# A three-block transformer pass on eight cores: one load queue in order of use, score products ahead of the maxima, and plain fp32 in place of split products

**Profile.** The page is one execution under the profiler, slowest core; times in us unless marked ns, Lnnn a source line. Parts: engine busy times, 40 slices in busy tenths (PEclk is TensorE's granted clock), DMA queues, the critical chain, the costliest instruction groups (busy, mean ns, idle before and its releaser), DMA issues.

```text
span 117.2 us, 1726 instructions; the slowest of 8 cores (111.9 to 117.2 us)
## 1 busy us (share of the span) xinstructions
PE 92.7 (79%) x637; PEld 74.3 (63%) x637; DVE 70.4 (60%) x176; ACT 57.3 (49%) x117; POOL 34.4 (29%) x53
## 2 busy tenths in 40 slices
PE   6809999798799605996996399579999597959980
PEld 2204587565466404785995399279998496629980
DVE  6432268653857306543899962635878745874862
ACT  4304454766261933604779882515763227426810
POOL 6519903465500072543072242000005500120000
PEclk9995899999999995599999959976999999999999
DMA  3989899995000000509506995000000000000002
GB/s 79 151 195 295 224 300 313 313 298 185 6 0 6 3 0 0 134 1 188 124 6 93 244 244 134 0 0 0 0 6 0 3 0 0 0 0 6 3 0 90
DMA packets 7065, 10.67 MB, mean 91 GB/s; under 512 B 784, under 2 KB 5136, under 8 KB 7056
## 3 DMA queue, kind: packets, MB, share of 16 engines
q1 hardware_dynamic: 4848, 6.60, 18.4%
q0 software_dynamic: 1920, 3.41, 14.1%
q10 hardware_dynamic: 288, 0.54, 3.1%
HBM read 7.93 MB, written 0.26 MB: 70 GB/s over the span
## 4 chain that ended last, share of the span: by engine, by line
PE 57%; DVE 14%; DMA 11%; ACT 9%; issue 4%; POOL 3%; SPq 0%; DVEq 0%
PE bank L788 41%; DMA wproj_lo<-in_wproj 6%; DMA x_in<-in_x 5%; PE bank L868 3%; PE bank L879 3%; POOL wfc_lo L241 2%; DVE hn L614 2%; PE bank L799 2%; ACT mid_lo L345 2%; DVE bnst L608 1%; DVE y L723 1%; PE bank L804 1%; PE bank L794 1%; PE bank L859 1%; PE bank L854 1%
## 5 line engine op out<-in xcount | busy, mean ns | idle before, releaser
L220 POOL TENSOR_TENSOR rstd<-mv,neg_half 128x1 f32<-128x1 f32 x8 | 5.1, 640 | 29.6 <-DVE mv L610 29.6
L551 DVE TENSOR_REDUCE m<-bank 128x2 f32<-128x512 f32 (+1 forms) x12 | 8.2, 689 | 4.4 <-PE bank L854 4.2
L794 PE MATMUL bank<-zeros_b 128*128 128x512 bf16 x25 | 9.2, 511 | 1.0 <-DVE zeros_b L493 1.0
L799 PE MATMUL bank<-ident,hn 128*128 128x128 f32 x10 | 2.3, 316 | 9.2 <-DVE hn L614 5.9
L351 ACT ACTIVATE probs<-bank 128x512 f32<-128x512 f32 x12 | 6.8, 597 | 5.5 <-PE bank L868 5.4
L241 POOL TENSOR_TENSOR wfc_lo<-wfc_raw,wfc_hi 128x512 fp32r<-128x512 f32 x4 | 5.0, 1267 | 13.8 <-ACT wfc_hi L341 13.8
L711 DVE SCALAR_TENSOR_TENSOR probs<-bank,columns,probs 128x256 f32<-128x256 f32 x12 | 5.8, 484 | 5.4 <-ACT probs L457 3.3
L457 ACT ACTIVATE probs<-bank,columns 128x256 f32<-128x256 f32 x12 | 5.7, 474 | 6.5 <-PE bank L788 6.3
L799 PEld LDWEIGHTS bank<-ident,hn 128*128 128x128 f32 x10 | 1.3, 153 | 10.9 <-DVE hn L614 6.6
L788 PE MATMUL bank<-in_hi,wfc_hi 128*128 128x256 f32 x24 | 6.2, 287 | 1.9 <-issue 1.0
L788 PE MATMUL bank<-wproj_hi,mid_hi 128*128 128x256 f32 x16 | 5.0, 329 | 2.8 <-DMA wproj_lo<-in_wproj 2.8
(11 more groups left out here) (230 smaller groups left out, 292.8 us busy)
## 6 DMA issues: line engine op xcount, KB each, us to landing
wfc_raw<-in_wfc SPq DMA_DIRECT2D x1, 1024.0 KB, 13.2
wproj_raw<-in_wproj SPq DMA_DIRECT2D x1, 1024.0 KB, 16.0
wproj_lo<-in_wproj POOLq DMA_DIRECT2D x2, 512.0 KB, 7.0
gate_raw<-in_gate_w SPq DMA_DIRECT2D x1, 768.0 KB, 15.6
up_raw<-in_up_w SPq DMA_DIRECT2D x1, 768.0 KB, 16.8
down_raw<-in_down_w SPq DMA_DIRECT2D x1, 768.0 KB, 13.9
gate_raw<-gate_lift POOLq DMA_DIRECT2D x2, 384.0 KB, 4.2
up_raw<-up_lift POOLq DMA_DIRECT2D x2, 384.0 KB, 6.5
```

The source lines that it names most:

```text
L220: pool.tensor_tensor(dst, src, neg_half[:, 0:dst.shape[1]], ALU.pow).then_inc(E(ok), 1)
L551: dve.reduce_max(dst, src, axis=AX_X).then_inc(E("max"), 1)
L794: pe.matmul(banks[b][:, :], zeros_b[:, :], zeros_b[:, :].unsqueeze(1).broadcast_to([P, 4, P]), start=True, stop=True)
L799: ins = pe.transpose(banks[b][:, c0 + P * k:c0 + P * k + P], src[:, tile(k)], ident[:, :])
```

**Timings so far.**

| | us |
|---|---|
| median of 3 runs | 120.17 (118.94 to 120.68) |
| the profiled execution | 118.9 |
| its span, slowest core (core 6) | 117.2 |
| spans of the other cores | 111.9 to 116.4 |

**Task.**

```
x = x + attn_a(ln(x))     # LayerNorm, 16 heads of 16 with one shared key and value head, causal, softmax;
                          # then LayerNorm, gelu(h @ wfc + bfc) @ wproj + bproj, both with their residuals
x = x + ffn(ln(x))        # down(silu(gate(x)) * up(x)), weights rounded to 8-bit floats, a scale a column
x = x + attn_b(ln(x))     # one head of 256, full softmax, q, k, v and output with biases
x = x + ffn(ln(x))        # the same weights as the first ffn
```

**Patch.** Loads: ScalarE's two loads move to SyncE's queue, columns behind x and rows behind wfc; wo, gate, wqkb, up, wproj, down follow in this order. y moves from GpSimd to VectorE. In the first attention the score tiles are issued further ahead, the turned maxima go in smaller groups to ScalarE and VectorE (turned_maxima), and copies of finished rows stand behind the last maximum. wfc_low(2) stands earlier on GpSimd, chunk 3 is VectorE's. The wo products of the first half stand behind the last value products; turn_weights(1) and the products of the biases with wqk (z, shift) move back, the latter to the end of the first ffn. wproj's products and the second attention take plain fp32 operands, with no parts; the query constant is a column that is taken off the negated maximum and added back, and no longer part of the scores. The last tile of down is one plain product of `full` in both ffns. The lifts of gate, up and down stand in one block on VectorE. Cut to its core:

```diff
-            for name, src in (("wkv", wkv), ("wq", wq), ("wo", wo), ("wfc", wfc), ("wqkb", w_qk_t), ("wproj", wproj),
-                              ("gate", gate_w), ("up", up_w), ("down", down_w), ("wvb", w_v), ("wout", w_out_t)):
+            load("columns", col_table[:, :], columns)
+            for name, src in (("wkv", wkv), ("wq", wq), ("wfc", wfc)):
+                load(name, raw[name][:, :, :], tiles(src))
+            load("rows", row_table[:, :], rows.partition_broadcast(P))
+            for name, src in (("wo", wo), ("gate", gate_w), ("wqkb", w_qk_t), ("up", up_w), ("wproj", wproj),
+                              ("down", down_w), ("wvb", w_v), ("wout", w_out_t)):
                 load(name, raw[name][:, :, :], tiles(src))
...
             wfc_low(1)
+            clear_later_keys(0)
+            clear_later_keys(1)
+            wfc_low(2)
...
-            wfc_low(2)
-            wfc_low(3)
...
             variance_power(2, 0)
-            drop_grid("gate", 0)
-            proj_low(0)
             variance_power(2, 1)
-            drop_grid("gate", 1)
-            proj_low(1)
-            drop_grid("up", 0)
-            drop_grid("up", 1)
-            drop_grid("down", 0)
+            for name in ("gate", "up", "down"):
+                for c in range(2):
+                    drop_grid(name, c)
             variance_power(3, 0)
-            drop_grid("down", 1)
...
-            maxima(0, 0, 0)
+            round_fc(1)
+            maxima(0, 0, 4, 0)
             exps(0, 1)
-            maxima(1, 4, 0)
-            exps(2, 3)
-            round_fc(1)
-            maxima(2, 0, 1)
-            exps(4, 5, 6, 7, 8, 9, 10, 11)
+            round_fc(2)
+            exps(2)
+            maxima(2, 0, 2, 1)
+            exps(3, 4)
+            maxima(3, 2, 2, 1)
+            exps(5, 6, 7, 8, 9, 10, 11)
...
                 maxima(s)
+            turned_maxima(1, 4, 0)
+            for s in range(5, 11):
+                maxima(s)
+            turned_maxima(4, 4, 0)
+            maxima(11)
+            turned_maxima(5, 6, 0)
             dve.wait_ge(E("pv"), 1)
             dve.tensor_copy(att_raw[0][:, :], banks[7][:, :]).then_inc(E("raw"), 1)
-            maxima(11)
-            dve.wait_ge(E("mt"), 4)
-            dve.tensor_scalar(qst[STACK:P, 4:8, tokens(1)], blocks(banks[5][STACK:P, :], 4), -1.0, None, ALU.mult)\
-                .then_inc(E("m4"), 1)
+            dve.wait_ge(E("pv"), 2)
+            dve.tensor_copy(att_raw[1][:, 0:2 * P], banks[3][:, 0:2 * P]).then_inc(E("raw"), 1)
...
+            lifted("gate", 0)
             norm(2, 0, wo_out[0])
-            dve.wait_ge(E("ts"), 2)
-            dve.tensor_copy(ao[:, :, tokens(1)], blocks(banks[5][:, H:], KT)).then_inc(E("ao"), 1)
-            lift_on("gate", 0)
+            dve.wait_ge(E("wo"), 2)
+            stats(2, 1, wo_out[1])
+            dve.wait_ge(E("wfc_hi"), 4)
+            dve.tensor_tensor(chunk(wfc_lo, 3, 4), chunk(raw["wfc"], 3, 4), chunk(wfc_hi, 3, 4).bitcast(F32), ALU.subtract)\
+                .then_inc(E("wfc_lo"), 1)
...
-            dve.wait_ge(E("mqk_hi"), 1)
-            dve.scalar_tensor_tensor(out=mqk[1], in0=blocks(banks[6][:, :], KT), scalar=H ** -0.5, in1=mqk[0].bitcast(F32),
-                                     op0=ALU.mult, op1=ALU.subtract).then_inc(E("mqk_lo"), 1)
+            undo("up", 1)
...
+            pe.wait_ge(E("ones"), 1)
+            pe.wait_ge(E("m_act"), 1)
+            shifted(0)
             shifted(1)
             pe.wait_ge(E("max"), 4)
-            turn_maxima(0, 0, 4, 4).then_inc(E("mt"), 1)
+            turn_maxima(0, 4, 4)
             scores(6)
-            pe.wait_ge(E("m"), 2)
...
+            pe.wait_ge(E("max"), 10)
+            turn_maxima(1, 4, 2)
             values(4, 3)
-            pe.wait_ge(E("max"), 12)
-            turn_maxima(2 * P, 1, 6, 2).then_inc(E("mt"), 1)
             pe.wait_ge(E("cleared"), 5)
...
-            turn_weights(0)
...
+            residual(1, 4, base1)
+            pe.wait_ge(E("loaded_wo"), 16)
+            pe.wait_ge(E("ao0"), 1)
+            head_output(0, 0, 0, last=False)
...
-            pe.wait_ge(E("wqk"), 1)
-            for i in range(HALVES):
-                head_output(i, PROJ[i], last=False, residual=base2)
+            residual(1, PROJ[1], base2)
+            for k in range(KT):
+                head_output(1, PROJ[1], k, last=False)
             pe.wait_ge(E("wqk"), 2)
-            b = col["bqkvb"]
...
             pe.wait_ge(E("wfc_lo"), 4)
+            pe.wait_ge(E("hi2_0"), KT)
             for c in range(FC_CHUNKS):
-                if c == 2:
-                    pe.wait_ge(E("shift"), 1)
-                fc_tile(c, in_hi, w["wfc"], True, False)
                 if c == 0:
+                    for k in range(KT):
+                        pe.wait_ge(E("hi2_1"), k + 1)
+                        accumulate([(banks[FC[0]][:, S * j:S * j + S], wp[:, k, tile(j)], in_hi[:, k, :])
+                                    for j in range(2) for wp in (wfc_hi, wfc_lo)], first=(k == 0), last=False)
                     for i in range(HALVES):
                         pe.wait_ge(E(f"lo_{i}"), 1)
-                fc_tile(c, in_lo, w["wfc"][0:1], False, True).then_inc(E("fc"), 1)
+                else:
+                    fc_tile(c, in_hi, (wfc_hi, wfc_lo), True, False)
+                fc_tile(c, in_lo, (wfc_hi,), False, True).then_inc(E("fc"), 1)
...
-                o = banks[PROJ[j]][:, 0:H]
-                pe.wait_ge(E("mid_hi"), c + 1)
-                accumulate([(o, mid_hi[:, t, tokens(j)], wp[:, t, :]) for t in (2 * c, 2 * c + 1) for wp in w["wproj"]],
-                           first=False, last=False)
-                pe.wait_ge(E("mid_lo"), c + 1)
-                return accumulate([(o, mid_lo[:, t, tokens(j)], w["wproj"][0][:, t, :]) for t in (2 * c, 2 * c + 1)],
-                                  first=False, last=(c == FC_CHUNKS - 1))
-
...
+                pe.wait_ge(E("gelu"), c + 1)
+                return accumulate([(banks[PROJ[j]][:, 0:H], full[:, t, tokens(j)], raw["wproj"][:, t, :])
+                                   for t in (2 * c, 2 * c + 1)], first=False, last=(c == FC_CHUNKS - 1))
...
-                    pe.wait_ge(E(ok), GATED_BEFORE[n] + t + 1)
-                    return accumulate([(banks[DOWN[j]][:, 0:H], src[:, t, tokens(j)], w8["down"][:, t, :])],
-                                      first=(t == 0 and ok == "fhi"), last=(t == MT_FF - 1 and ok == "flo"))
+                    pe.wait_ge(E(ok), SPLIT_BEFORE[n] + t + 1)
+                    pe.matmul(banks[DOWN[j]][:, 0:H], src[:, t, tokens(j)], w8["down"][:, t, :],
+                              start=(t == 0 and ok == "fhi"), stop=False)
+
+                def down_whole(j, t):
+
+                    pe.wait_ge(E("fuse"), GATED_BEFORE[n] + t + 1)
+                    return pe.matmul(banks[DOWN[j]][:, 0:H], full[:, t, tokens(j)], w8["down"][:, t, :].bitcast(F32),
+                                     start=False, stop=True)
...
                 for j in range(HALVES):
-                    for t in range(MT_FF - 2, MT_FF + 1):
-                        if t < MT_FF:
-                            down(j, t, mid_hi, "fhi")
-                        ins = down(j, t - 1, mid_lo, "flo")
-                    ins.then_inc(E(f"down_made_{j}"), 1)
-
-            pe.wait_ge(E("mqk_lo"), 1)
+                    down(j, last - 1, mid_lo, "flo")
+                    down_whole(j, last).then_inc(E(f"down_made_{j}"), 1)
...
+            for t in range(KT):
+                accumulate([(banks[1][:, t:t + 1], wqk[:, KT + k, tile(t)], b[:, k:k + 1]) for k in range(KT)])
+                accumulate([(banks[1][:, KT + t:KT + t + 1], wqk[:, k, tile(t)], b[:, KT + k:KT + k + 1]) for k in range(KT)])
+            accumulate([(banks[1][:, 2 * KT:2 * KT + 1], b[:, k:k + 1].broadcast_to([P, P]), b[:, KT + k:KT + k + 1])
+                        for k in range(KT)]).then_inc(E("z"), 1)
...
+                o = banks[(3, 0)[i]][:, S:S + 1]
+                accumulate([(o, in_full[:, k, tokens(i)], shift[:, KT + k:KT + k + 1]) for k in range(KT)]
+                           + [(o, ident[:, :], shift[:, 2 * KT:])]).then_inc(E("cq"), 1)
+
+            pe.wait_ge(E("shift"), 1)
+            pe.wait_ge(E("in4_0"), 1)
+            query_constant(0)
             pe.wait_ge(E("hn_1"), 4)
-            pe.wait_ge(E("bvo"), 1)
             turn_apart(2, 1, hn[:, 1, :]).then_inc(E("T_1"), 1)
...
-                o = banks[(5, 6)[r]][:, 0:S]
-                accumulate([(o, wp[:, k, tile(r)], in_hi[:, k, :]) for k in range(KT) for wp in mqk], last=False)
-                if r == 0:
-                    pe.wait_ge(E("lo_0"), 3)
-                    pe.wait_ge(E("lo_1"), 3)
-                accumulate([(o, mqk[0][:, k, tile(r)], in_lo[:, k, :]) for k in range(KT)], first=False)\
+                accumulate([(banks[(5, 6)[r]][:, 0:S], mqk[:, k, tile(r)], in_full[:, k, :]) for k in range(KT)])\
```

(62 more changed lines are left out.)

405 lines of the change are left out of this document (169 added, 236 removed).

**Outcome.** The kernel now needs 9.4% less time.

The changed kernel takes **108.63 us** (median of four runs, 107.97 to 109.48) against 119.9 of the kernel before: a ratio of 0.906 [0.894, 0.919]. The forecast was 104.3, the range 101 to 109. So 11.3 us came, of 15.9 forecast. The profiled execution took 107.97; its slowest core is core 3.

The account below looks back on a forecast made before the run. The prediction took queues to bound the kernel's middle and TensorE the gated stages. Its terms, -2.5 -2.4 -8.9 -3.4 +0.8 +0.7, sum to -15.7 us: 103.2 from the profiled 118.9, scaled to 104.3 us, range 101 to 109.

Parts of the forecast that it names:

- Unit prices: TensorE at full clock: 0.118 us per fp32r product of 256 columns, 0.433 per plain fp32 product.
- Start: Loads: rows no longer competes with x, so x's second half lands earlier; -2.5 us, at least nothing, at most 3.9.
- Rival (b): The start doesn't move, as x's second half is late for loads behind it on its own queue; 106.8 us, 15%.
- First attention: Scores issued ahead of maxima, and two wo products moved behind the last value products: -2.4 us.
- Last value products to the end of fc: Middle of the kernel: the hole from GpSimd's queue goes, 23.2 us become 14.3; -8.9 us, ends 4.4 and 9.8.
- Rival (a): Hole before fc only half gone, held by VectorE's longer queue or the wqk copy; 108.8 us, 20%.
- fc to the first gated product: End of fc to first gated product: plain wproj without DMA wait or split steps; -3.4 us.
- Gated stages: Both ffns: the last down tile as one plain product a half costs 0.4 us a stage, +0.8 us together.
- The remark on the clock: First gated stage: the slow part from the half clock is left as is; if it goes, 1.6 us more gain.
- Second attention: Plain fp32 products, one-column records and a later second transpose, less splits: +0.7 us together, ends -1.5 and +2.
- rival (d): Slower than before: gaps keep the clock at 0.5 in some 58 plain products, over 122.6 us from 43 on; 3%.
- Rival (f): Granted clock stays lowered in every dense stretch, in all cores; 119.5 us, 1%.

Follow-up runs that it names:

- The three parts together: Kernel before with the new load order, the power ahead of the last two wfc_low, and plain fp32 wproj: 106.10 us, ratio 0.887.
- The power alone: Kernel before with variance_power(2, 0) moved ahead of the last two wfc_low on GpSimd's queue: 114.03 us, ratio 0.950.
- the run with parts: Changed kernel with the last down tile by parts again in both ffns: 108.18 us, too spread for a ratio.
- The thin run by parts: Changed kernel with the second attention by parts and the shift products behind g, so no fuller stretch ahead: 105.65 us, ratio 0.883.
- the run with z moved: Changed kernel with z's twenty one-column records moved ahead of the first gated stage, second attention still plain fp32: 109.96 us.
- the runs by parts: Changed kernel with the second attention by parts, with four full-width records ahead of the first transpose or behind g: 105.24 and 105.65 us.

**Why the prediction held in sign and range and missed by 4.3 us.**

**Unit prices.** 0.118 and 0.433 hold at the full clock: fc's four tiles take 41.76 to 47.70, 5.94 us for 5.7, and wproj 47.70 to 54.60, 6.90 for 6.93.

**Start.** -2.5 on core 6's rows, as forecast. But one core's rows were taken for all: the load order alone gave 4.7 us [2.7 to 5.7 by the ratio's ends], since on other cores rows had delayed wkv. On some of them the clock was lowered besides (core 3), which the prediction had not counted at the start. GpSimd had rows at 14.57, so the thin cover held. Rival (b) is out.

**First attention.** -2.1 of -2.4. The three parts together don't move this stage (21.04 us). The new order of scores and maxima had no run of its own.

**Last value products to the end of fc.** -9.3 of -8.9. The power alone gives 6.3 of the kernel's time and leaves a second wait behind it, which is gone in the change, with its later DMAs and earlier wfc_low. fc waited 0.64 us for in_hi, within the 1.0 allowed. Rival (a) is out: normalisation follows statistics by 1.56 us, not 6.78.

**fc to the first gated product.** -3.1 of -3.4, and plain wproj alone -4.0. The lifts end at 52.9, and the first output's statistics follow at once (52.81), as walked through. TensorE still waits 1.79 us ahead of the ffn, for VectorE's undo of up.

**Gated stages.** +0.4 each, as forecast, shown by the run with parts. The remark on the clock, that the slow part stays unless something changes it, held: 10.50 on core 3.

**Second attention: the step that failed.** "Together +0.7", with ends -1.5 and +2, was +4.4 us on the slowest core. Two sizes were off. At the full clock the work is +1.4 (19.53 against 18.16). The one-column records cost 1.1 (19.53 less 18.46) where 0.4 was allowed; without them the stage is 0.3 over before, as the other items of the term made it. The larger, 3.0 on core 3 (22.52 less 19.53) and up to 5.5, is the granted clock of 0.5, at which four plain products take 3.55 us for 1.73. The prediction had this as rival (d), but priced it as all or nothing over 58 products, from 43 of them on, and against it put one row of eight records at full clock behind a dense stretch. What came was its mild form: about seven plain products in one stage (3.0 us by 0.43). That the gaps matter is shown by filling them (-4.7 us), and that the plain form matters by going back to parts (-4.2). The thin run by parts shows that gaps alone don't bring the second fall, and the run with z moved that z's records aren't needed for it. Whether it takes the plain products themselves or the six one-column products of the query constant among them is not separated: the runs by parts lack both. z's records have a loss of their own, the fall at the first place, beside their 1.1 us.

Once down, the clock is not back at once with work. On core 3 it stays at 0.5 from 78.5 to 85.3 us, and TensorE is busy all the time; on core 6 it stays there from 71.1 to 84.7, with 12.5 us of work. Why plain products with gaps lose the clock, and split ones with nearly the same busy time (14.61 us in 18.1 against 14.57 in 18.5) don't, stays open; so does what makes one core keep it and its neighbour lose it in the same program.

Rival (f) had the whole of each dense stretch lowered. No trace shows it: each of them has the granted clock at 1.0 or 0.5 and nothing between, with means of 0.91 to 1.00. The Trainium skill (TensorE: Matmul & The Clock Gate, "Seeing it yourself") describes a limiter that takes a whole die to 13/16 once three of its cores run dense matmuls. These traces don't agree with it; in executions without a trace two cores have means of 0.78 to 0.79, twice, in the kernel before, and what held them there is open. The Trainium skill (FP8 and Floating Point Precision, "TensorE Precision Notes") gives true fp32 four passes. By that and the 0.118 us of an fp32r product an estimate for wproj's sixteen products is 7.55 us; they took 6.90.

Of the 4.3 us missed, 3.7 are this term (4.4 less 0.7). The other terms together miss by 0.6, each between -0.4 and +0.5.

**What to carry to other kernels.**

Most of the gain was order, not arithmetic: an instruction on which the chain waits should not stand behind unrelated ones in an in-order queue, and the loads needed first should not share the engines with later ones. Trading split products for plain fp32 saves waits where TensorE runs densely (wproj, -4.0 us), but where it works in gaps look at the granted clock on every core first; five dummy products in the gaps gave back 4.7 us, as much as going back to split products did (4.2). One-column products in a row are thin work too: behind twenty of them the clock fell on some cores of every kernel version but one. Price a stage on several cores, as the slowest one after the change may be bound by what another core showed before.

**What the runs showed of the hardware that was not expected.**

- A stage with gaps and plain fp32 products showed a granted clock of 0.5 in seven of eight cores; filled with five products it was 1.00 in four cores, and the others took 1.5 us longer.
- Behind twenty one-column records the granted clock fell to 0.5 on 22 of 64 cores, 2.4 to 3.5 us after their start; on 48 cores without these records there, on none.
- The loss comes in steps that repeat over cores and kernels: the first gated stage takes 8.95 or 10.50 us on 15 of 16 cores of the changed kernel (10.23 on the other), the second attention of the changed kernel 19.53, 20.7, 21.2, 22.5 or 25.0.
- One 512 KB load on a second queue (and 18.5 KB ahead of it) moved the second half of x by up to 2.5 us and, on another core, held wkv until 10.01 us.
